# Bias rows written into PSUM by ScalarE, and an earlier scan beside a sparse pass, in a four-layer graph network

**Profiler page.** How to read it: one execution, slowest core, us unless ns; L and a number is a source line. 1 busy time by engine, 2 the same in 40 slices (tenths; PEclk the granted TensorE clock), 3 DMA queues, 4 the chain that set the end, 5 groups by cost and what they waited for, 6 DMA issues and landing times. The chain is left out here.

```text
span 7039.3 us, 103113 instructions
## 1 busy us (share of the span) xinstructions
PE 4902.6 (70%) x26012; PEld 3312.9 (47%) x26012; DVE 4480.5 (64%) x8278; ACT 2790.4 (40%) x5782; POOL 4343.5 (62%) x4335
## 2 busy tenths in 40 slices
PE   0068799999788799999989999967777771321110
PEld 0045566666566577777744444434444441221100
DVE  8845577777688688888833333378888882654420
ACT  0034455555455344444422222257777771110000
POOL 0067766663677576666556666556666662677777
PEclk9999999999999899999999999978878885555555
DMA  0023366666688699888845555433333338643321
GB/s 22 8 71 86 97 197 196 196 197 188 212 271 275 186 259 252 252 251 251 244 143 161 159 159 159 149 104 101 100 100 100 100 95 271 185 115 93 92 64 39
DMA packets 899323, 1090.55 MB, mean 155 GB/s; under 512 B 137109, under 2 KB 543521, under 8 KB 895492
## 3 DMA queue, kind: packets, MB, share of 16 engines
q1 hardware_dynamic: 757158, 816.08, 38.0%
q0 software_dynamic: 137984, 221.55, 12.2%
q10 hardware_dynamic: 4032, 51.38, 2.1%
HBM read 652.84 MB, written 497.99 MB: 163 GB/s over the span
## 5 line engine op out<-in xcount | busy, mean ns | idle before, releaser
L968 PE MATMUL bank<-ident,gat 128*128 128x128 f32 x2352 | 441.6, 318 | 806.8 <-DVE zT L1896 736.8
L1242 ACT ACTIVATE mbuf<-t 128x512 f32<-128x512 f32 x490 | 308.9, 630 | 1530.9 <-DVE t L1930 743.2
L1080 PE MATMUL bank<-W2s,hT 128*128 128x128 f32 x6272 | 816.6, 284 | 0.0
L1080 PEld LDWEIGHTS bank<-W2s,hT 128*128 128x128 f32 x6272 | 741.3, 194 | 89.9 <-issue 89.9
L1064 PE MATMUL bank<-x1T,W1x 128*128 128x512 f32 x1568 | 775.6, 607 | 8.7 <-ACT x1T L1232 5.1
L968 PEld LDWEIGHTS bank<-ident,gat 128*128 128x128 f32 x2352 | 303.7, 164 | 961.4 <-issue 770.3
L749 POOL DMA_INDIRECT pays<-PAY,s_q x392 | 377.1, 962 | 488.3 <-DVE s_v L1762 340.0
L968 PE MATMUL bank<-ident,x 128*128 128x128 f32 x3136 | 496.2, 281 | 209.6 <-DVE x L1863 187.2
L736 POOL DMA_INDIRECT Y<-x,d_out x392 | 423.8, 1081 | 321.0 <-ACT x L1281 226.5
L723 POOL DMA_INDIRECT gat<-X,d_x x392 | 393.6, 1004 | 329.8 <-issue 263.6
L1313 ACT ACTIVATE hT<-bank,b1u 128x512 f32<-128x512 f32 x784 | 496.2, 686 | 243.0 <-PE bank L1067 236.8
(11 more groups left out here) (359 smaller groups left out, 11372.4 us busy)
## 6 DMA issues: line engine op xcount, KB each, us to landing
X<-x SPq DMA_DIRECT2D x588, 256.0 KB, 2.9
fB<-row_s_same SPq DMA_DIRECT2D x392, 256.0 KB, 5.0
Y<-x SPq DMA_DIRECT2D x294, 256.0 KB
xT<-in_x_fm SPq DMA_DIRECT2D x196, 256.0 KB, 4.9
ffB<-rows_last_notlast SPq DMA_DIRECT2D x98, 512.0 KB
out_rows<-Y ACTq DMA_DIRECT2D x28, 1792.0 KB, 56.7
Z1T<-zT SPq DMA_DIRECT2D x98, 256.0 KB
Z1E<-zE SPq DMA_DIRECT2D x98, 256.0 KB
```

The source lines that it names most:

```text
L968: mm = pe.transpose(dst[:, t, :], tiles[t], ident[:, :])
L1080: mm = pe.matmul(bMLP[:, t, :], hT[h][s][:, t * P:(t + 1) * P], W2s[:, h, :], start=False, stop=h == HC - 1, skip_group_check=True)
L1242: act.activation(sq[k % 3][s % 2], [bT1, t2[s], bSK, t2[s]][k][:, :, :], ACT.Square).then_inc(S(f"squared{k}", s), 1)
```

**Starting point.**

| | before |
|---|---|
| median of 3 runs | 7044.18 us (7035.29 to 7050.24) |
| profiled execution, time / span | 7041.42 / 7039.3 us |
| TensorE matmul busy | 4902.6 us (70%) |
| VectorE (DVE) busy | 4480.5 us (64%) |
| ScalarE (ACT) busy | 2790.4 us (40%) |
| GpSimd (POOL) busy | 4343.5 us (62%) |

**Reference program.**

```python
x = _layernorm(x + _L0_gnn_ref(x, src, dst, edge_weight, W, b))        # [X, AX, A2X, A3X] @ W0 + b0
x = _layernorm(x + _L1_gnn_ref(x, edge_index, edge_attr, u, ...))      # relu(feat @ W1 + b1) @ W2 + b2 + x
x = _layernorm(x + _L2_gnn_ref(x, edge_index, Wq, ..., Wskip, bskip))  # attention over edges + x @ Wskip + bskip
x = _layernorm(x + _L3_gnn_ref(x, edge_weight, src, dst))              # (x + 3 * A x) / 4
# A Z = segment_sum(edge_vals[:, None] * Z[edge_col], edge_row)
```

**Patch.** Two rows of bias are computed once with TensorE and kept in SBUF on all partitions (seed_a, seed_c). For each group ScalarE copies a row, repeated four times, into the bank, after the bank's last reader; TensorE's matmuls then only accumulate. The bias matmul of the attention pass stays. ScalarE's list of stages is rotated so that the copies stand before the relu and behind the square of t2. In VectorE's list beside the first sparse pass z_scan goes from behind p1 (reduction of the second square) to before l2 (the second layer's sum). A semaphore is also renamed in the setup of two later passes.

```diff
+            for k, dst in enumerate((bT1, bMLP)):
+                mm = pe.matmul(dst[:, :, :], ones3[:, :], bias3[:, k:k + 1, :].to_broadcast([3, T, P]),
+                               start=True, stop=True, skip_group_check=True)
+            mm.then_inc(S("u_part"), 1)
...
-                prior(pe, "ln1_out", s, c)
+                ready(pe, "seeded_a", s, c)
...
-                bias(bT1, 0)
...
-                prior(pe, "t2", s, c)
-                bias(bMLP, 1)
+                ready(pe, "seeded_c", s, c)
...
+            act.wait_ge(S("u_part"), 2)
+            act.copy(seed_a[:, :], bT1[:, 0, :])
+            act.copy(seed_c[:, :], bMLP[:, 0, :]).then_inc(S("b1u"), 1)
+            act.wait_ge(S("b1u"), 2)
+
+            def seed(kind, name, bank_, row, freed, first=0):
+
+                def stage(i, s):
+                    c = ci(kind, i + first)
+                    if kind != "node" and void(act, i, s, (name, c, 1)):
+                        return
+                    prior(act, freed, s, c)
+                    act.copy(bank_[:, :, :], row[:, :].rearrange("p (o f) -> p o f", o=1).to_broadcast([P, T, P])
+                             ).then_inc(S(name, s), 1)
+                return stage
+
+            def seed_mm1(kind, first=0):
+                return seed(kind, "seeded_a", bT1, seed_a, "ln1_out", first)
+
+            def seed_mlp(kind, first=0):
+                return seed(kind, "seeded_c", bMLP, seed_c, "t2", first)
...
             def node(first):
-                return ((square("node", 0, first), 0), (std("node", 0, first), 0), (x2_out("node", first), 3),
-                        (relu("node", first), 1), (square("node", 1, first), 2), (std("node", 1, first), 2),
-                        (x1_out("node", first), 0), (square("node", 2, first), 3), (std("node", 2, first), 3))
+                return ((seed_mm1("node", first), 0), (relu("node", first), 2), (square("node", 1, first), 3),
+                        (seed_mlp("node", first), 2), (std("node", 1, first), 3), (x1_out("node", first), 1),
+                        (square("node", 2, first), 4), (std("node", 2, first), 4), (square("node", 0, first), 0),
+                        (std("node", 0, first), 0), (x2_out("node", first), 3))
...
-            steps(act, EI, (square("s", 0), 1), (std("s", 0), 1), (relu("s"), 2), (x2_out("s"), 4), (x_src, 0),
-                  (square("s", 1), 3), (std("s", 1), 3), (x1_out("s"), 1), (square("s", 2), 4),
+            steps(act, EI, (square("s", 0), 1), (std("s", 0), 1), (relu("s"), 2), (seed_mm1("s"), 0), (x2_out("s"), 4),
+                  (x_src, 0), (square("s", 1), 3), (seed_mlp("s"), 2), (std("s", 1), 3), (x1_out("s"), 1), (square("s", 2), 4),
                   (std("s", 2), 4), peeled=1)
-            steps(act, EI, (x1_out("d"), 0), (square("d", 1), 2), (std("d", 1), 2), (relu("d"), 1), peeled=1)
+            steps(act, EI, (x1_out("d"), 0), (square("d", 1), 2), (seed_mlp("d"), 1), (std("d", 1), 2), (relu("d"), 1),
+                  peeled=1)
...
             n2, p0, n1, l2, p1, p2, n3 = node(N0)
-            steps(dve, EI, n2, p0, n1, (z_weigh(0), 1), l2, p1, (z_scan(0), 2), p2, n3, peeled=1)
+            steps(dve, EI, n2, p0, n1, (z_weigh(0), 1), (z_scan(0), 2), l2, p1, p2, n3, peeled=1)
```

More of the change, by code:

```diff
@@ L170, in gnn_kernel @@
         bias3 = sb("bias3", [3, 3, P], BF16)
+        seed_a, seed_c = sb("seed_a", [P, P]), sb("seed_c", [P, P])
         s_q, s_src, s_v, s_out, d_x1, d_out = (sb(n, [P, EC], I32) for n in (
@@ L1327, in node @@
             def node(first):
-                return ((square("node", 0, first), 0), (std("node", 0, first), 0), (x2_out("node", first), 3),
-                        (relu("node", first), 1), (square("node", 1, first), 2), (std("node", 1, first), 2),
-                        (x1_out("node", first), 0), (square("node", 2, first), 3), (std("node", 2, first), 3))
+                return ((seed_mm1("node", first), 0), (relu("node", first), 2), (square("node", 1, first), 3),
+                        (seed_mlp("node", first), 2), (std("node", 1, first), 3), (x1_out("node", first), 1),
+                        (square("node", 2, first), 4), (std("node", 2, first), 4), (square("node", 0, first), 0),
+                        (std("node", 0, first), 0), (x2_out("node", first), 3))
             steps(act, N0, *node(0))
-            steps(act, EI, *node(N0)[:2], (z_rows(0), 4), *node(N0)[2:], peeled=1)
-            steps(act, N2, (half(z_rows(1), 1), 4), *node(N0 + EI)[:2], (half(z_rows(1), 0), 3), *node(N0 + EI)[2:],
-                  peeled=1)
+            steps(act, EI, *node(N0)[:-1], (z_rows(0), 4), *node(N0)[-1:], peeled=1)
+            steps(act, N2, *node(N0 + EI)[:-3], (half(z_rows(1), 1), 4), *node(N0 + EI)[-3:-1],
+                  (half(z_rows(1), 0), 3), *node(N0 + EI)[-1:], peeled=1)
             all_slots(act, "st_z2", 2 * EI * 16)
@@ L2113, in _ @@
             dve.memset(mbuf[SL - 1][:, :], 0.0)
-            dve.memset(agg[SL - 1][:, :], 0.0).then_inc(S("sums0"), 1)
-            dve.wait_ge(S("sums0"), 1)
+            dve.memset(agg[SL - 1][:, :], 0.0).then_inc(S("carry0"), 1)
+            dve.wait_ge(S("carry0"), 3)
             steps(dve, EI, (scale34, 4), (att_max, 1), (att_weigh, 2), (att_scores, 0), (att_sum, 2), (att_out, 3), peeled=1)
             all_slots(dve, "agg_turned", EI)
-            dve.memset(zT[SL - 1][:, :], 0.0).then_inc(S("sums0"), 1)
-            dve.wait_ge(S("sums0"), 2)
+            dve.memset(zT[SL - 1][:, :], 0.0).then_inc(S("carry0"), 1)
+            dve.wait_ge(S("carry0"), 4)
             def fin_scale(i, s):
```

**Predicted.** Time per group was taken as a loop through engines working in order, 9.30 us beside the first sparse pass; 73 - 30 - 30 - 16 - 6 = -9 us gave 7035 us, range 6990 to 7080.

**After the run.** The kernel needs nearly the same time, 0.49% less.

| | before | after |
|---|---|---|
| median | 7039.12 us (5 runs) | 7008.06 us (5 runs, 7005.51 to 7008.65) |
| ratio after / before, over all runs (the two medians alone give 0.9956) | | 0.9951, 95% interval 0.9939 to 0.9963 |
| span of the profiled execution | 7039.3 us | 7006.8 us |

What follows compares the result with a forecast made beforehand.

Steps and rivals of the forecast that it cites:

- moved scan, beside the first sparse pass: VectorE beside the first sparse pass: sum starts later, third square's reduction waits for ScalarE; 98 x 0.75 = 73 us lost.
- bias gone, pass "s": Pass of the third scan: the sum waits 0.34 us for TensorE, so 98 x 0.31 = 30 us go.
- bias gone, pass "d": Last MLP pass over edges: the bias starts after the wait for ScalarE, so 30 us go.
- bias gone, beside the second sparse pass: The 52 groups beside the second sparse pass: removing the second layer's bias saves 16 us.
- node groups alone: The 44 plain node groups: the copy ahead of the relu delays the square, leaving a gain of 6 us.
- Only one of the two bias matmuls mattered: TensorE: of the bias matmuls removed, only the second layer's lies on the loops, 0.31 us to the next matmul.
- room on ScalarE: ScalarE, outside the plain node groups: has room for two copies of about 0.6 us per group.
- The strongest way to be wrong: Third-scan pass: copies push ScalarE's square of t late, slack some 0.3 us; the 30 us are lost, 7070 us.

**Why the prediction was right in direction, and too cautious.**

**The main cause.** The changed kernel is 0.5% faster (7008 against 7039 us) because the bias matmul of the second layer leaves the loop that sets each group's time, which goes with a gain of some 83 us over three passes (42 in pass "s", 32 in pass "d", 9.5 beside the second sparse pass), and because the moved scan takes most of that back: the first sparse pass is 55 us longer. With the scan put back alone the kernel took 6945 us; the scan moved alone in the kernel before made 7109 us out of 7046. The two halves of the change work against each other.

**The forecast was 7035 us, 9 us below the 7044 us known when it was made; measured were -31 us in the medians and -32.5 us in the spans.** The mechanisms of both sides were right and the sizes were off:

| term, us | forecast | measured |
|---|---|---|
| moved scan, beside the first sparse pass | +73 | +54.6 |
| bias gone, pass "s" | -30 | -41.8 |
| bias gone, pass "d" | -30 | -32.0 |
| bias gone, beside the second sparse pass | -16 | -9.5 |
| node groups alone | -6 | -8.7 |
| gap behind the node groups | nothing | +11.9 |
| other gaps, start and tail | nothing | -7.0 |

That the gains add up to nearly what was forecast, 92 us against 82, is in part luck: pass "s" gave 12 us more and the second sparse pass 6 us less. And the forecast was hardly a choice of direction, with a chance of 0.38 for faster by over 0.2% and of 0.33 for slower.

**The moved scan: right mechanism, price too high.** The prediction said that the sum starts later because the scan now stands ahead of it, and that VectorE then waits for ScalarE's third square, since nothing fills that gap. The trace shows this wait, 1.33 us in each group, where the kernel before had none of note. The price was put at 1.27 - 0.48 us, less a little, 0.75 us or 73 us in all. Measured: 9.30 to 9.91 us per group, 0.61 us, and 54.6 us in all. The scan is 1.27 us long, but the sum starts 1.19 us after it; in the kernel before the sum started 1.15 us behind the start of the weighing, against 1.79 us now, so the sum is 0.64 us later, and that is nearly all of the 0.61. With the bias matmuls kept, the same move cost 0.68 us per group and 60 us in all. So the bias that is gone gave some 6 us in this pass after all, where the prediction had nothing. The whole pass grew by less than 0.61 us times its groups, since the kernel before had some disturbed groups there (mean 9.39 against a median of 9.30 us) and the changed one fewer (9.94 against 9.91).

**The bias matmul: its price was read from one distance, and there are more.** The prediction took 0.31 us, the time from the start of the bias to the next matmul. Pass "s" gave 0.46 us per group, 41.8 us instead of 30. Read from the turn ahead of it, the distance to the second layer's first matmul was 2852.71 - 2850.77 = 1.94 us with the bias and is 2904.50 - 2902.97 = 1.53 us without: 0.41 us. Another 0.1 us is in the matmuls themselves, 2.05 us before and 1.95 us now: their first weight load starts 0.11 us ahead of them, under the turn (2904.39 and 2904.50), where it had started together with them. That is 0.51 us at this place, of which 0.46 us show in the loop. A second bias added to the first cost only 0.19 us per group in pass "s"; so over half of what the removed one gave there seems to be not its own length but the gaps and the weight load around it, as far as a second matmul can stand for the first. Where the bias stood behind a wait for the relu, in pass "d", the matmuls take 2.05 us as before, only the shorter distance counted, and there the forecast of 30 us met 32.

**Only one of the two bias matmuls mattered: right.** The prediction set the first matmul's bias to nothing. With only that one replaced by a copy and the scan put back, the kernel took 7047 us against 7043, no difference, and all passes but the node groups ran as before; with only the second layer's replaced, 6896 us.

**The copies: room on ScalarE, but not at every place.** A copy of 128x512 fp32 from SBUF to PSUM took 0.58 to 0.59 us, as assumed. The Trainium skill, ScalarE: Activation LUTs, What ACT_TABLE_LOAD costs, gives 186 ns + 0.833 N for an ACTIVATE with immediate operands, from which I estimate 0.61 us for N = 512, and an overlap of 93 ns for neighbours; the trace is near both (0.58 to 0.59 for the copy, and 0.07 us of overlap: a copy of 0.59 us and the relu behind it start 0.52 us apart, 1161.34 and 1161.86). The prediction left only 6 us for the 44 node groups, as the copy ahead of the relu delays the square. It does: with the copies in other places the groups fell from 9.21 to 8.79 us. Beside the first sparse pass the same delay of 0.4 us was hidden behind the larger one of the scan, and came out once the scan was back.

**The strongest way to be wrong did not happen.** It was that the copies delay ScalarE's square in pass "s". ScalarE reached that square 0.17 us early.

**What the prediction did not see.** The 8.7 us that the node groups gained were lost again: the gap behind them grew by 11.9 us. VectorE waits 13.6 us there for the payload that GpSimd gathers, where it waited 7.3 us for ScalarE before. GpSimd needs 10.2 us per group in that pass, more than the other engines, and turned to the next pass 15 us behind the last sum of the node groups even in the kernel before; so a shorter group of the other engines could not bring the next pass forward by much. In the changed kernel GpSimd was moreover 7.8 us later than before (838.9 against 831.1 us), as its DMAs took 1.01 us each on average between 430 and 760 us, instead of 0.99; why is not shown. With the node groups at 8.8 us the gap was even 53 us, and it fell to 34.5 us, and the kernel from 6896 to 6870 us, when GpSimd had seven instead of eight DMAs per group.

**Not settled:** why the second sparse pass gained 0.19 us per group and not 0.3 (with the scan of the first pass put back it was 0.26 us, and the pass 526.7 us long), and why the granted clock fell more often in the kernel with two biases and in the node groups of the kernel with the first copy alone.

**What to carry to other kernels.**

Before an instruction is moved ahead of a wait, look at what it covers where it stands: here the scan was hiding another engine's work, and the wait that came back (1.33 us) was longer than the wait that it filled (0.48 us). A small matmul in a chain can cost the gaps around it as well as its own time, and here it did so only on the loop that sets the group's time; try each of several such instructions alone. When a pass gets shorter, check the engine that only prepares for the next one, since it may take the gain back at the border.

**What the runs showed of the hardware that was not expected.**

- A bias matmul of 3 bf16 rows and 512 columns between fp32 matmuls cost 0.46 us of loop time in pass "s" and 0.31 us in pass "d"; a second one behind it cost 0.19 us and 0.26 us there.
- ScalarE writes a row repeated four times from SBUF into a PSUM bank in 0.58 to 0.59 us, hardly longer than its copies out of PSUM (0.56 to 0.61 us).
- GpSimd issues one indirect DMA of 128 rows every 1.28 us on average (10.23 us for eight), 0.30 us of it between two; in a pass with eight of them per group GpSimd stayed behind engines that needed 8.8 to 9.35 us.
- In two of the kernels 18 of 43 node groups ran over 10 us, each with a stretch in which the granted TensorE clock was 0.5; in one of them the second layer's 16 matmuls took 3.23 us in such a stretch of pass "d" and 2.05 us outside.
